# Full attention, first head pair: filler products left out, and its row-maximum scores spread over four PSUM banks instead of two

## The chip, the cores and the metric

The kernel runs on all 8 cores of one Trainium2 chip. A core has five engines that work side by side and meet only in semaphores: TensorE (PE in the rows, its weight loads PEld), VectorE (DVE), ScalarE (ACT), GpSimd (POOL) and SyncE (SP), which here issues DMAs. PE writes to PSUM, eight banks of 128 x 512 fp32 values; DVE and ACT read from there.

The cores share nothing while they run: cores 2b and 2b+1 take batch b and keep different query rows, and nobody waits for a neighbour. The metric is the device time in microseconds (us) of the slowest core. So an edit is worth what it does to whichever core ends last after it.

## The reference, cut to what matters

The input is 4 x 1024 x 128. A first block adds a causal attention and a small linear layer. A second block normalizes the result and adds a full attention with 16 heads of width 8 and a six-layer branch of local attention and feed-forward layers. The change lies in the full attention:

```
q, k = q * cos + rotate_half(q) * sin, k * cos + rotate_half(k) * sin
attn = softmax(einsum('bhqd,bhkd->bhqk', q, k) / sqrt(8))
out = einsum('bhqk,bhkd->bhqd', attn, v)
x = x + out.reshape(B, T, 128) @ w_out.T + b_out + six_layer_branch(xn)
```

## The kernel before, in words

A core goes through phases one after the other: loads, first normalization, causal attention (until about 300 us), second normalization (`norm1_phase`, until about 361 us), full attention (`full_attention_phase`, until about 530 us on core 1), then the six local layers and the output. Between two phases all engines meet.

The full attention treats the 16 heads as 8 pairs, n = 0 to 7, with 640 query rows (`QT` = 5 tiles of 128) and 1024 keys a core. For one pair:

- R1 and C: PE transposes the staged queries (5 transposes) and keys (8) into a shared bank, ACT copies them out (`operand_copied`, L1136).
- F0 to F19 (L1007): twenty 128 x 512 score products, one each for a query tile, a half of the keys and a head. DVE reduces each to a row maximum: D0 to D19 (L1091). The maximum of both halves is MR (L1095).
- MX on POOL (L965, L967) writes the maxima into the staged queries as two extra columns; R2: PE transposes the staged queries again, ACT copies them out.
- S0 to S15 (L1021): the transposed scores, keys on partitions, already less their maximum; ACT takes the exponential of each pair of them (L1126). V0 to V7 (L1033): the product with the values; BK: the result is turned back, DVE divides it (L1099, L1102).

The eight banks of `fa_ps` are given out by hand. Banks 0 to 3 (`S_BANK`) hold the transposed scores S, in two sets of two. Banks 4 and 5 (`G_BANK` + `FA_BANK`, r % 2) hold the scores of F in turn, bank 6 holds R1, C, R2 and BK in turn, bank 7 the value products. Before an F is written, `bank_free` lets PE wait until DVE has reduced what stood in the bank. `fa_before` works out who that is by going through PE's order once.

The order of each engine is written out by hand: `FA_TENSOR`, `FA_SCALAR`, `FA_VECTOR`, `FA_POOL` list pieces with an offset, and `steps` runs cycle c with piece (p, off) for pair c + off. PE treats three pairs in one cycle: S and V of one, F6 to F19 of the next, R1, C, F0 to F5 of the one after. The first cycles are a ramp: F0 to F5 of pair 0 stand in the second cycle from the start; the third has F6 to F19 of pair 0 with R1 and C of pair 1 in between, then F0, F1, F2 of pair 1, R2 of pair 0, F3, F4, F5 of pair 1; and the fourth begins with S0 of pair 0. DVE takes the maxima in the order of pairs: D0 to D19 of pair 0, MR of pair 0, D0 of pair 1 and so on.

During this ramp there is little for PE to do, and the kernel puts filler products there: `keep_busy` (L42 to L47) issues products of a 128 x 128 identity with 256 columns whose result nobody reads. There are 16 at the head of the phase, 4 behind each F of pair 0, 10 ahead of R2 of pair 0 and 8 ahead of S0 of pair 0. They write to bank 0, which is free until S0. The normalization before has fillers of its own.

SP loads the weights of the first two local layers during the pairs, part k once k value products are done. The local phase works from them.

Of the kernel before, what the change touches and what calls it, by code (L numbers as in the profile page):

```python
# [6 lines left out]
BF16 = mybir.dt.bfloat16  # L7
F16 = mybir.dt.float16
FP8 = mybir.dt.float8e4
ALU = mybir.AluOpType  # L10
ACT = mybir.ActivationFunctionType
AX = mybir.AxisListType

P = 128
# [5 lines left out]
QT = 5  # L20
Q_ROWS = QT * P
# [820 lines left out]
def fa_use(piece):  # L842

    if piece[0] == "F":
        return "D" + piece[1:]
    return piece if piece in ("R1", "C", "R2", "BK") else None


def fa_before():

    last, before = {}, {}
    for c in range(FA_FIRST, FA_LAST + 1):
        for piece, off in FA_TENSOR:
            use = fa_use(piece)
            if use and 0 <= c + off < FA_DUOS:
                before[use, c + off] = last.get(FA_BANK[use])
                last[FA_BANK[use]] = (use, c + off)
    return before


# [5 lines left out]
def full_attention_phase(nc, keep):  # L866
# [12 lines left out]
    with ExitStack() as ctx:  # L879
# [10 lines left out]
        znT = m.sb("fa_znT", [P, 2, 3 * P])  # L890
        wout = m.sb("fa_wout", [P, DIM])
        ps = m.ps("fa_ps", [P, 8, 512])
        S_BANK, G_BANK, Z_BANK = 0, 4, 7
        sem = lambda name: m.sem("fa_" + name)
        w_loaded, biased, staged_first, staged, val_staged = sem("w_loaded"), sem("biased"), sem("staged_first"), sem("staged"), sem("val_staged")
        operand_mm = {k: sem(f"operand_mm_{k}") for k in ("R1", "C", "R2")}
# [16 lines left out]
            if value > 0:  # L913
                eng.wait_ge(sem, value)

        def shared(piece):

            return ps[:, G_BANK + FA_BANK[piece], :]

        def stage_parts(eng, n, sides, done):  # L920

# [7 lines left out]
        with nc.Block() as block:  # L929
# [51 lines left out]
            @block.tensor  # L981
            def _(pe):

                def bank_free(n, piece):

                    before = FA_BEFORE[fa_use(piece), n]
                    if before is None:
                        return
                    user, pair = before
                    if user[0] == "D":  # L990
                        pe.wait_ge(reduced, FIRST * pair + int(user[1:]) + 1)
                    elif user == "BK":
                        pe.wait_ge(zn_done, pair + 1)
                    else:
                        pe.wait_ge(operand_copied[user], pair + 1)

                def do(n, slot, piece):
                    s = slot % 2
                    if piece[0] == "F":
                        r = int(piece[1:])  # L1000
                        t, half, k = r // 4, r // 2 % 2, r % 2
                        if r == 0:
                            pe.wait_ge(operand_copied["R1"], n + 1)
                            pe.wait_ge(operand_copied["C"], n + 1)
                        bank_free(n, piece)
                        o = slice(ROWS * k, ROWS * (k + 1))
                        pe.matmul(shared(fa_use(piece)), rows1[s][o, t * P:(t + 1) * P], colT[slot][o, half * HALF_SEQ:(half + 1) * HALF_SEQ],  # L1007
                                  start=True, stop=True).then_inc(f_filled, 1)
                        if n == 0:
                            keep_busy(pe, keep, ps[:, S_BANK], 4)  # L1010
                    elif piece[0] == "S":
                        u = int(piece[1:])
                        j, half = u // 2, u % 2
                        if u == 0:
                            if n == 0:
                                keep_busy(pe, keep, ps[:, S_BANK], 8)
                            pe.wait_ge(operand_copied["R2"], n + 1)
                        at_least(pe, exp_done, ST * n + u - 1)
                        for k in range(2):
                            o = slice(ROWS * k, ROWS * (k + 1))  # L1020
                            last = pe.matmul(ps[:, S_BANK + 2 * (u % 2) + k, 0:HALF_Q], colT[slot][o, j * P:(j + 1) * P],  # L1021
                                             rows2[s][o, half * HALF_Q:(half + 1) * HALF_Q], start=True, stop=True)
                        last.then_inc(st_filled, 1)
                    elif piece[0] == "V":
                        j = int(piece[1:])
                        if j == 0:
                            pe.wait_ge(val_staged, n + 1)
                            at_least(pe, zT_copied, n)
                        pe.wait_ge(exp_done, ST * n + 2 * j + 2)
                        for half in range(2):  # L1030
                            for k in range(2):
                                o = VC * (2 * half + k)
                                last = pe.matmul(ps[o:o + VC, Z_BANK, 0:HALF_Q], val[s][:, j, k, :], prob[:, j % 2, k, half * HALF_Q:(half + 1) * HALF_Q],  # L1033
                                                 start=(j == 0), stop=(j == TILES - 1))
                        last.then_inc(pv_done, 1)
                    elif piece == "BK":
                        pe.wait_ge(zT_copied, n + 1)
                        bank_free(n, piece)
                        for t in range(QT):
                            for half in range(2):  # L1040
                                lo, hi = max(t * P, half * HALF_Q), min((t + 1) * P, (half + 1) * HALF_Q)
                                if lo < hi:
                                    o = slice(2 * VC * half, 2 * VC * (half + 1))
                                    last = pe.matmul(shared(piece)[lo - t * P:hi - t * P, t * 2 * VC:(t + 1) * 2 * VC],
                                                     zT[:, lo - half * HALF_Q:hi - half * HALF_Q], keep.ident[:, o], start=True, stop=True)
                        last.then_inc(back_filled, 1)
                    else:
                        if piece == "R2":
                            if n == 0:
                                keep_busy(pe, keep, ps[:, S_BANK], 10)  # L1050
                            pe.wait_ge(parts_done, n + 1)
                        else:
                            if n == 0:
                                pe.wait_ge(staged_first, len(SPLITS) * (2 if piece == "C" else 1))
                            at_least(pe, staged, STAGED * n)
                        bank_free(n, piece)
                        side = 1 if piece == "C" else 0
                        for t in range(TILES if side else QT):
                            last = pe.transpose(shared(piece).bitcast(BF16)[:, t * P:(t + 1) * P],
                                                stage[:, s, side, t].rearrange("p k c -> p (k c)"), keep.identb[:])  # L1060
                        last.then_inc(operand_mm[piece], 1)

                keep_busy(pe, keep, ps[:, S_BANK], 16)
                steps(pe, do, FA_TENSOR)
                pe.wait_ge(w_loaded, 16)

                pe.wait_ge(zn_done, FA_DUOS)
                for u in range(len(O_GROUPS) + 1):
                    if u < len(O_GROUPS):
                        at_least(pe, o_copied, u - 1)  # L1070
                        for t, tile in enumerate(O_GROUPS[u]):
                            last = pe.transpose(ps[:, S_BANK + u % 2, t * P:(t + 1) * P], keep.y_mid[:, 1 + tile, :], keep.ident[:])
                        last.then_inc(o_t, 1)
                    if u > 0:
                        v = u - 1
                        pe.wait_ge(o_copied, v + 1)
                        at_least(pe, o_add, v - 1)
                        for t in range(len(O_GROUPS[v])):
                            last = pe.matmul(ps[:, S_BANK + 2 + v % 2, t * P:(t + 1) * P], znT[:, v % 2, t * P:(t + 1) * P], wout[:], start=True, stop=True)
                        last.then_inc(o_mm, 1)  # L1080

            @block.vector
            def _(dve):

                def do(n, slot, piece):
                    s = slot % 2
                    if piece[0] == "D":
                        r = int(piece[1:])
                        t, half, k = r // 4, r // 2 % 2, r % 2
                        dve.wait_ge(f_filled, FIRST * n + r + 1)  # L1090
                        dve.tensor_reduce(row_max[:, s, t, k, half:half + 1], shared(piece), AX.X, ALU.max).then_inc(reduced, 1)  # L1091
                    elif piece == "MR":
                        dve.wait_ge(reduced, FIRST * n + FIRST)
                        at_least(dve, parts_done, n - 1)
                        dve.tensor_reduce(max_of[:, s], row_max[:, s], AX.X, ALU.max).then_inc(max_done, 1)  # L1095
                    else:
                        z = shared("BK")[:, 0:QT * 2 * VC].rearrange("p (a c) -> p a c", c=VC)
                        dve.wait_ge(back_filled, n + 1)
                        dve.reciprocal(rden[:, s], z[:, :, L1_HD]).then_inc(rden_done, 1)  # L1099
                        dve.wait_ge(rden_done, n + 1)  # L1100
# [15 lines left out]
            def _(act):  # L1116

                def do(n, slot, piece):
# [13 lines left out]
                    else:  # L1132
                        k = piece[1:]
                        dst = {"R1": rows1[s], "C": colT[slot], "R2": rows2[s]}[k]
                        act.wait_ge(operand_mm[k], n + 1)
                        act.copy(dst[:], shared(k).bitcast(BF16)[:, 0:SEQ if k == "C" else Q_ROWS]).then_inc(operand_copied[k], 1)  # L1136

                steps(act, do, FA_SCALAR)
                for u, tiles in enumerate(O_GROUPS):
# [733 lines left out]
```

## Time and profile before

| what | value |
|---|---|
| median of 3 runs | 1121.35 us (1120.65, 1121.35, 1126.5) |
| the profiled execution | 1119.31 us |
| its span, slowest core (core 1) | 1117.5 us |
| spans of all cores | 1094.9 to 1117.5 us |
| busy on core 1 | PE 89%, DVE 77%, ACT 60%, POOL 37% |
| filler products of this phase (L47, fa_ps) | 114, 25.5 us busy |

The span runs from a core's first instruction to its last; the execution's time is 1.8 us longer than the span of the slowest core. A row of a timeline has start, time of busy union, engine, line, operation, what it writes and reads, a form (for a matmul rows*columns of the array, then the moving operand's size), a count of merged instructions, and in brackets the idle time of the engine before them with what ended it. PEclk is TensorE's granted clock: 1.00 is 2.4 GHz, 0.50 is 1.2 GHz. The busy time of PE is modelled with the latency of a product in it, so 90% busy isn't 90% of its peak.

### The profile page before, as it was taken

Reading aid. Unit: us, or ns where it says so; the run is one execution under the profiler, and the core shown is the slowest. Engines: PE = TensorE matmul, PEld = TensorE weight load, DVE = VectorE, ACT = ScalarE, POOL = GpSimd, SP = SyncE. Lnnn points to the kernel's source line nnn. Section 1 sums busy time; section 2 is a strip of 40 time slices with the busy share of each in tenths; the row PEclk is TensorE's granted clock in tenths of the full one; section 3 lists DMA queues with packets and bytes.
Section 4 is the critical chain, followed back from the end, with each engine's and each line's share of the span. In section 5 each row is a group of like instructions: output and inputs, shape, how many; then the busy total and the mean of one; then the engine's idle time right before and its main releaser. Section 6 shows DMA issues by size and latency. Waiting matters only on the chain. (4 is left out here: it accounts for less than half of the span.)

```text
span 1117.5 us, 34102 instructions; the slowest of 8 cores (1094.9 to 1117.5 us)
## 1 busy us (share of the span) xinstructions
PE 991.7 (89%) x13485; PEld 652.5 (58%) x13485; DVE 860.2 (77%) x1669; ACT 671.7 (60%) x1328; POOL 414.6 (37%) x621
## 2 busy tenths in 40 slices
PE   1799999999966999998789998999999899899974
PEld 0465666666645333433356677667677667676764
DVE  4688888888846468882778798889888888888842
ACT  1465555655522057786546776768677777677653
POOL 2000000000005021213667577676657576666610
PEclk9999999999987589999889999999999999999995
DMA  4000000000000102200122232423333333332210
GB/s 104 1 1 1 1 1 2 1 1 1 1 1 16 58 29 70 70 25 1 48 68 68 54 100 76 119 75 102 87 94 86 92 92 89 86 96 72 56 43 13
DMA packets 47497, 55.89 MB, mean 50 GB/s; under 512 B 12654, under 2 KB 26732, under 8 KB 47340
## 3 DMA queue, kind: packets, MB, share of 16 engines
q1 hardware_dynamic: 47340, 53.71, 17.7%
q8 instruction: 109, 1.79, 0.6%
q14 instruction: 48, 0.39, 0.1%
HBM read 20.91 MB, written 0.33 MB: 19 GB/s over the span
## 5 line engine op out<-in xcount | busy, mean ns | idle before, releaser
L1431 POOL TENSOR_TENSOR lo_rot<-lo_by_cos,lo_by_sin 128x512 f32<-128x512 f32 x120 | 151.6, 1273 | 60.9 <-DVE lo_by_sin L1647 60.8
L1091 DVE TENSOR_REDUCE fa_row_max<-fa_ps 128x1 f32<-128x512 f32 x160 | 104.3, 687 | 34.8 <-PE fa_ps L1007 33.3
L1537 PE MATMUL lo_ps<-lo_wqk,lo_xT 128*128 128x512 f32 x240 | 118.1, 635 | 2.9 <-ACT lo_xT L1719 2.3
L563 ACT ACTIVATE ca_prob<-ca_ps,ca_neg_max 128x256 f32<-128x256 f32 (+7 forms) x128 | 93.8, 738 | 40.5 <-DVE ca_neg_max L509 39.8
L735 POOL TENSOR_SCALAR n_var<-n_meanvar 128x4 f32<-128x4 f32 x2 | 0.5, 226 | 312.2 <-DVE n_meanvar L688 312.2
L1454 POOL TENSOR_TENSOR lo_unit<-lo_rot,lo_rnorm 128x1024 f32<-128x1024 f32 x60 | 112.8, 1900 | 0.0
L1126 ACT ACTIVATE fa_prob<-fa_ps 128x640 f32<-128x640 f32 x128 | 83.9, 713 | 22.1 <-PE fa_ps L1021 18.4
L1645 DVE TENSOR_TENSOR lo_by_cos<-lo_ps,lo_tables 128x512 f32<-128x512 f32 x120 | 80.5, 671 | 21.1 <-ACT lo_square L1723 20.0
L469 PE MATMUL ca_ps<-ident,ca_prob 128*128 128x128 f32 x576 | 86.4, 286 | 7.1 <-DVE ca_prob L525 3.2
L469 PEld LDWEIGHTS ca_ps<-ident,ca_prob 128*128 128x128 f32 x576 | 65.3, 144 | 44.4 <-issue 18.9
L509 DVE TENSOR_REDUCE ca_neg_max<-ca_ps 128x2 f32<-128x256 f32 (+3 forms) x64 | 86.9, 1358 | 2.2
L1537 PEld LDWEIGHTS lo_ps<-lo_wqk,lo_xT 128*128 128x128 f32 x240 | 45.4, 201 | 71.9 <-issue 61.4
L459 PE MATMUL ca_ps<-ca_colT,ca_rowT 64*128 64x512 f32 (+3 forms) x384 | 78.8, 522 | 7.3 <-ACT ca_prob L563 7.1
L1723 ACT ACTIVATE lo_square<-lo_ps 128x512 f32<-128x512 f32 x120 | 68.7, 596 | 23.4 <-PE lo_ps L1537 22.0
L1651 DVE TENSOR_REDUCE lo_sumsq<-lo_square 128x8 f32<-128x512 f32 x120 | 75.7, 673 | 0.0
L516 DVE COPY ca_probT<-ca_ps 128x512 f32<-128x512 f32 x80 | 50.6, 632 | 24.5 <-PE ca_ps L469 24.0
L572 ACT COPY ca_probT<-ca_ps 128x512 f32<-128x512 f32 (+1 forms) x80 | 43.6, 545 | 42.7 <-PE ca_ps L469 42.7
L481 PE MATMUL ca_ps<-ca_probT,ca_val 128*64 128x256 f32 (+1 forms) x640 | 67.5, 361 | 1.4 <-DVE ca_probT L516 0.9
L1547 PEld LDWEIGHTS lo_ps<-ident,lo_unit 128*128 128x128 f32 x480 | 54.9, 141 | 21.3 <-issue 18.2
L1547 PE MATMUL lo_ps<-ident,lo_unit 128*128 128x128 f32 x480 | 62.4, 273 | 4.2 <-POOL lo_unit L1454 2.4
L1588 PE MATMUL lo_ps<-lo_vblocks,lo_probT 64*32 64x64 f32 x3840 | 48.1, 225 | 18.9 <-issue 18.9
L1542 PE MATMUL lo_ps<-lo_wv,lo_xT 128*128 128x512 f32 x120 | 63.1, 607 | 1.0 <-issue 1.0
(179 smaller groups left out, 2237.0 us busy)
## 6 DMA issues: line engine op xcount, KB each, us to landing
lo_vblocks<-lo_vrows SPq DMA_DIRECT2D x180, 128.0 KB, 2.4
lo_vblocks<-lo_vrows SPq DMA_DIRECT2D x120, 64.0 KB, 2.1
lo_wqk<-in_Wqk SPq DMA_DIRECT2D x48, 128.0 KB, 3.0
lo_wv<-in_Wv SPq DMA_DIRECT2D x24, 128.0 KB, 2.8
lo_wo<-in_Wo SPq DMA_DIRECT2D x24, 128.0 KB, 2.5
lo_w<-in_W SPq DMA_DIRECT2D x12, 170.5 KB
l_wqkv<-in_l_w SPq DMA_DIRECT2D x3, 512.0 KB, 10.9
ff_shifted<-y_mid SPq DMA_DIRECT2D x30, 31.8 KB
```

The source lines that it names most:

```text
L459: last = pe.matmul(sc[:, h, k:e], rowT[par][r, t * P:(t + 1) * P], colT[par][r, k:e], start=True, stop=True)
L469: last = pe.transpose(ps[:, T_BANK + g % 2, k * P:(k + 1) * P], prob[:, (TILES * n + t) % 3, h, j * P:(j + 1) * P], keep.ident[:])
L509: dve.tensor_reduce(neg_max[:, t, :], sc[:, :, 0:(t + 1) * P], AX.X, ALU.max, negate=True).then_inc(max_done, 1)
L563: last = act.activation(prob[:, (TILES * n + t) % 3, h, 0:(t + 1) * P], sc[:, h, 0:(t + 1) * P], ACT.Exp, bias=neg_max[:, t, h:h + 1], acc ...
L1091: dve.tensor_reduce(row_max[:, s, t, k, half:half + 1], shared(piece), AX.X, ALU.max).then_inc(reduced, 1)
L1126: act.activation(prob[:, j % 2, :, half * HALF_Q:(half + 1) * HALF_Q], ps[:, S_BANK + 2 * (u % 2):S_BANK + 2 * (u % 2) + 2, 0:HALF_Q], ACT ...
L1431: pool.tensor_tensor(rot[:, g].rearrange("p h d -> p (h d)"), by_cos[:, g], by_sin[:, g], ALU.add).then_inc(rot_done[g], 1)
L1454: pool.tensor_tensor(unit[:, a:b].rearrange("p c h d -> p (c h) d"), rot[:, a:b].rearrange("p c h d -> p (c h) d"), rnorm[:, s, 8 * a:8 * ...
L1537: pe.matmul(bank, tokens, wqk[ls][:, col:col + 512], start=True, stop=True).then_inc(qk_mm[c], 1)
L1547: last = pe.transpose(bank[:, j * P:(j + 1) * P], c[:, j * P:(j + 1) * P], keep.ident[:])
L1645: dve.tensor_tensor(oc, src, table(0, 0, LOC_HD), ALU.mult).then_inc(rot_parts[g], 1)
L1651: dve.tensor_reduce(sumsq[:, s, 8 * g:8 * g + 8], square[:, g].rearrange("p (h d) -> p h d", d=LOC_HD), AX.X, ALU.add).then_inc(sumsq_done ...
```

## The change

The three `keep_busy` calls for pair 0 go: 4 behind each of the twenty F, 8 ahead of S0, 10 ahead of R2. The 16 at the head of the phase stay. And the bank of an F now depends on the pair: for pair 0 it is r % 4, one of the banks 0 to 3 that S uses later; for all other pairs it is bank 4 or 5 as before. `fa_before` works out the waits with the new banks. The other hunks only hand the pair's number to `shared`.

```diff
+def fa_bank(use, n):
+
+    if n == 0 and use[0] == "D":
+        return int(use[1:]) % 4
+    return 4 + FA_BANK[use]
...
-                before[use, c + off] = last.get(FA_BANK[use])
-                last[FA_BANK[use]] = (use, c + off)
+                bank = fa_bank(use, c + off)
+                before[use, c + off] = last.get(bank)
+                last[bank] = (use, c + off)
...
-        S_BANK, G_BANK, Z_BANK = 0, 4, 7
+        S_BANK, Z_BANK = 0, 7
...
-        def shared(piece):
+        def shared(piece, n):
 
-            return ps[:, G_BANK + FA_BANK[piece], :]
+            return ps[:, fa_bank(piece, n), :]
...
                                   start=True, stop=True).then_inc(f_filled, 1)
-                        if n == 0:
-                            keep_busy(pe, keep, ps[:, S_BANK], 4)
...
                         if u == 0:
-                            if n == 0:
-                                keep_busy(pe, keep, ps[:, S_BANK], 8)
                             pe.wait_ge(operand_copied["R2"], n + 1)
...
                         if piece == "R2":
-                            if n == 0:
-                                keep_busy(pe, keep, ps[:, S_BANK], 10)
                             pe.wait_ge(parts_done, n + 1)
```

## Rows read from the trace of the kernel before

**Rows 1.** The page of core 1: its span, the granted clock in 40 slices.
```profile
span 1117.5 us, 34102 instructions; the slowest of 8 cores (1094.9 to 1117.5 us)
...
PEclk9999999999987589999889999999999999999995
```

**Rows 2.** Spans and mean granted clock of three cores.
```profile
core 1: 1117.5 us, clock 0.953
...
core 3: 1096.7 us, clock 0.975
...
core 7: 1097.8 us, clock 0.975
```

**Rows 3.** Stretches of core 1, then core 3: length, busy PE, PEld, DVE, ACT, POOL, PEclk, DMA.
```profile
367.70:401.60 33.90, 33.11 (x125) 13.71 (x123) 15.23 (x23) 1.71 (x2) 0.67 (x3) 0.50 0.01 3
...
365.00:388.40 23.40, 22.12 (x142) 11.34 (x143) 17.75 (x27) 2.40 (x3) 2.95 (x15) 1.00 0.13 44
```

**Rows 4.** Timeline of core 3 (clock 1.00): F0 of pair 0, later one round.
```profile
365.02 0.37 PE L1007 MATMUL fa_ps<-fa_colT,fa_rows 64*128 64x512 bf16 x1 [1.19 <-ACT fa_colT L1136]
...
370.18 0.39 PE L1007 MATMUL fa_ps<-fa_colT,fa_rows 64*128 64x512 bf16 x1
...
370.49 0.61 PE L47 MATMUL fa_ps<-identb 128*128 128x256 bf16 x4
370.60 0.69 DVE L1091 TENSOR_REDUCE fa_row_max<-fa_ps 128x1 f32<-128x512 f32 x1 [0.17 <-PE fa_ps L1007]
...
371.04 0.39 PE L1007 MATMUL fa_ps<-fa_colT,fa_rows 64*128 64x512 bf16 x1
```

**Rows 5.** Timeline of core 1 (clock 0.50): the same round.
```profile
371.45 0.61 PE L1007 MATMUL fa_ps<-fa_colT,fa_rows 64*128 64x512 bf16 x1
...
371.99 1.04 PE L47 MATMUL fa_ps<-identb 128*128 128x256 bf16 x4
372.10 0.69 DVE L1091 TENSOR_REDUCE fa_row_max<-fa_ps 128x1 f32<-128x512 f32 x1 [0.81 <-PE fa_ps L1007]
...
372.96 0.61 PE L1007 MATMUL fa_ps<-fa_colT,fa_rows 64*128 64x512 bf16 x1
```

**Rows 6.** Timeline of core 1: F0 and D0, D19, MR, POOL, fillers, R2, copy, S0.
```profile
366.36 0.37 PE L1007 MATMUL fa_ps<-fa_colT,fa_rows 64*128 64x512 bf16 x1 [1.19 <-ACT fa_colT L1136]
...
366.77 0.69 DVE L1091 TENSOR_REDUCE fa_row_max<-fa_ps 128x1 f32<-128x512 f32 x1 [3.43 <-PE fa_ps L1007]
...
396.08 0.69 DVE L1091 TENSOR_REDUCE fa_row_max<-fa_ps 128x1 f32<-128x512 f32 x1 [0.81 <-PE fa_ps L1007]
396.81 0.17 DVE L1095 TENSOR_REDUCE fa_max_of<-fa_row_max 128x10 f32<-128x20 f32 x1
...
397.43 0.23 POOL L967 TENSOR_TENSOR fa_stage<-fa_max_of,fa_stage 128x10 bf16<-128x10 f32 x1
...
398.88 2.32 PE L47 MATMUL fa_ps<-identb 128*128 128x256 bf16 x10
...
400.99 0.74 PE L1059 MATMUL fa_ps<-identb,fa_stage 128*128 128x128 bf16 x5
...
401.77 0.69 ACT L1136 COPY fa_rows<-fa_ps 128x640 bf16<-128x640 bf16 x1 [8.22 <-PE fa_ps L1059]
...
404.16 0.31 PE L1021 MATMUL fa_ps<-fa_rows,fa_colT 64*128 64x320 bf16 x2
```

**Rows 7.** Timeline of core 3: S0, and five D that find their scores ready.
```profile
388.40 0.31 PE L1021 MATMUL fa_ps<-fa_rows,fa_colT 64*128 64x320 bf16 x2
...
388.96 3.08 DVE L1091 TENSOR_REDUCE fa_row_max<-fa_ps 128x1 f32<-128x512 f32 x5 [0.72 <-PE fa_ps L1007]
```

**Rows 8.** Stretches: pairs and head of local layers on core 1; that head on core 3.
```profile
430.00:440.00 10.00, 9.92 (x98) 4.06 (x97) 8.66 (x17) 8.13 (x14) 3.37 (x16) 1.00 0.28 78
533.40:538.20 4.80, 4.80 (x6) 2.17 (x7) 1.73 (x4) 1.19 (x2) 0.59 (x1) 0.50 0.00 0
...
516.70:520.20 3.50, 3.50 (x5) 1.51 (x6) 1.08 (x3) 0.66 (x2) 0.00 (x0) 0.53 0.00 0
```

More of the change, by code:

```diff
@@ L1006, in do @@
                         o = slice(ROWS * k, ROWS * (k + 1))
-                        pe.matmul(shared(fa_use(piece)), rows1[s][o, t * P:(t + 1) * P], colT[slot][o, half * HALF_SEQ:(half + 1) * HALF_SEQ],
+                        pe.matmul(shared(fa_use(piece), n), rows1[s][o, t * P:(t + 1) * P], colT[slot][o, half * HALF_SEQ:(half + 1) * HALF_SEQ],
                                   start=True, stop=True).then_inc(f_filled, 1)
-                        if n == 0:
-                            keep_busy(pe, keep, ps[:, S_BANK], 4)
                     elif piece[0] == "S":
@@ L1043, in do @@
                                     o = slice(2 * VC * half, 2 * VC * (half + 1))
-                                    last = pe.matmul(shared(piece)[lo - t * P:hi - t * P, t * 2 * VC:(t + 1) * 2 * VC],
+                                    last = pe.matmul(shared(piece, n)[lo - t * P:hi - t * P, t * 2 * VC:(t + 1) * 2 * VC],
                                                      zT[:, lo - half * HALF_Q:hi - half * HALF_Q], keep.ident[:, o], start=True, stop=True)
@@ L1058, in do @@
                         for t in range(TILES if side else QT):
-                            last = pe.transpose(shared(piece).bitcast(BF16)[:, t * P:(t + 1) * P],
+                            last = pe.transpose(shared(piece, n).bitcast(BF16)[:, t * P:(t + 1) * P],
                                                 stage[:, s, side, t].rearrange("p k c -> p (k c)"), keep.identb[:])
@@ L1090, in do @@
                         dve.wait_ge(f_filled, FIRST * n + r + 1)
-                        dve.tensor_reduce(row_max[:, s, t, k, half:half + 1], shared(piece), AX.X, ALU.max).then_inc(reduced, 1)
+                        dve.tensor_reduce(row_max[:, s, t, k, half:half + 1], shared(piece, n), AX.X, ALU.max).then_inc(reduced, 1)
                     elif piece == "MR":
@@ L1096, in do @@
                     else:
-                        z = shared("BK")[:, 0:QT * 2 * VC].rearrange("p (a c) -> p a c", c=VC)
+                        z = shared("BK", n)[:, 0:QT * 2 * VC].rearrange("p (a c) -> p a c", c=VC)
                         dve.wait_ge(back_filled, n + 1)
@@ L1135, in do @@
                         act.wait_ge(operand_mm[k], n + 1)
-                        act.copy(dst[:], shared(k).bitcast(BF16)[:, 0:SEQ if k == "C" else Q_ROWS]).then_inc(operand_copied[k], 1)
+                        act.copy(dst[:], shared(k, n).bitcast(BF16)[:, 0:SEQ if k == "C" else Q_ROWS]).then_inc(operand_copied[k], 1)
                 steps(act, do, FA_SCALAR)
```

## The prediction

> **What bounds the kernel now.** The metric is the slowest core, and the cores wait for nobody, so I read the list of cores first: core 1 needs 1117.5 us at a mean clock of 0.953, cores 3 and 7 need 1096.7 and 1097.8 at 0.975 [rows 2]. The program is the same on each, so 20.8 us lie between core 1 and core 3 that no instruction explains. The second view is the page's row of the clock: beside the end of the run, the one deep hole is its fourteenth slice, at 0.5, about 363 to 391 us [rows 1]. There the full attention takes the row maxima of its first pair.
>
> The table of stretches shows the hole exactly: core 1 stands at 0.50 for 33.9 us, with PE busy in 33.11 of them and DVE in 15.23 only; on core 3 the clock is 1.00 from F0 to S0, 23.4 us, and PE is again the busiest with 22.12 [rows 3]. What PE does there is mostly filler. The timeline shows a round at full clock: F, four fillers, next F 0.86 us later (370.18 to 371.04), DVE idle 0.17 us ahead of its 0.69 us reduction [rows 4]. At half clock F takes 0.61 instead of 0.39, the fillers 1.04 instead of 0.61, and the next F comes after 1.51 us (371.45 to 372.96), with DVE idle 0.81 us [rows 5]. So PE with its fillers sets the pace of the ramp on all cores, and on core 1 it does so at half speed.
>
> From F0 to S0, core 1 needs 404.16 - 366.36 = 37.80 us [rows 6] and core 3 388.40 - 365.02 = 23.38 us [rows 4, 7]. The difference, 14.4, is the larger part of the 20.8 us. From S0 to the end, core 1 needs 1117.5 - 404.16 = 713.3 us and core 3 1096.7 - 388.40 = 708.3 us [rows 2, 6, 7]: 5.0 us, in later phases. The last 1.4 is that core 1 reaches F0 later.
>
> **The change, part by part**, as times after F0 on core 1.
>
> *Fillers behind F, 80 products.* Without them an F is followed by the next F whose bank is free. Two limits are left. One is DVE: five reductions that find their scores ready take 3.08 us together [rows 7], the last of them 0.69 [rows 4], so they start every (3.08 - 0.69) / 4 = 0.60 us. The other is the loop through a bank.
>
> *Four banks instead of two.* F of a bank follows the start of the reduction that frees it by 0.86 us (372.10 to 372.96), and that bank's reduction follows F by 0.65 (371.45 to 372.10), at half clock [rows 5]. Through two banks that allows a reduction every 1.51 / 2 = 0.76 us, through four every 0.38. So two banks would bound, and four leave it to DVE at 0.60: worth 20 x 0.16 = 3 us if the clock is low. R1 and C of pair 1, which PE does between these F, would be noticed if they held DVE up; four banks have up to three filled ahead, 1.8 us of work for DVE, and five transposes take 0.74 us at half clock [rows 6], so I cost them at nothing, at 1 us if that cover is gone.
>
> D0 starts 0.41 us after F0 [rows 6], D19 then at 0.41 + 19 x 0.60 = 11.8; MR follows D19's start by 0.73 (396.08 to 396.81): 12.5. Bounds of the pitch: 0.60, and 0.69 if no two reductions overlap; that end adds 1.7 us.
>
> *The 10 fillers ahead of R2* took 398.88 to 400.99, 2.1 us at half clock [rows 6]. What is late next is POOL: its second step ends at 397.43 + 0.23, 0.85 us after MR's start, so 13.4. PE also has F0, F1 and F2 of pair 1 ahead of R2 in its order. F0 and F1 now have banks 4 and 5 for themselves and wait for nobody; F2 waits for D0 of pair 1, which follows MR. I take R2 at 13.9; at the latest at 12.5 + (398.88 - 396.81) = 14.6. The copy starts 0.78 us after R2 and takes 0.69 (401.77): 15.4.
>
> *The 8 fillers ahead of S0* stood beside F3 to F5 of pair 1 and the copy; what remains ahead of S0 is that copy and F5, which waits for D3 of pair 1: 12.7 + 3 x 0.60 = 14.5 for its start, 0.75 to F5, so 15.3. S0 at 15.5. Nothing else queues on the new waits: S0 wants banks 0 and 1, and R2 already stands behind all twenty maxima. SP's weight loads and POOL's staging are counted from pieces of the pairs and move forward with them.
>
> Core 1 so gains 37.80 - 15.5 = 22.3 us, core 3 23.38 - 15.5 = 7.9. Bounds on core 1: 19.9 (pitch 0.69, R2 at the latest) and 22.6 (copy 0.48 after R2, as at full clock).
>
> *What the clock does without fillers* is the price. In the ramp PE is then left with an F every 0.60 us, and the trace of before has no such stretch. I expect half clock on all cores before S0. The ramp as costed bears it, being DVE's. But the pairs don't: there PE is busy 9.92 of 10 us at full clock [rows 8]. At half clock an F takes 0.61 for 0.39, 1.56 times [rows 4, 5], so each us at half clock loses up to 0.56 / 1.56 = 0.36. How long would it stay? The nearest rows are the dense start of the local layers: half clock for 4.8 us on core 1, for most of 3.5 on core 3, until it rises [rows 8]. Six us cost 6 x 0.36 = 2.2; I take 2.0. Lower bound 0 (the exponentials set the pace meanwhile, or the clock holds). Upper bound: as long as core 1's 33.9 us [rows 3], 12.2 us.
>
> The Trainium skill, TensorE: Matmul & The Clock Gate, section "Why this matters for your kernels", speaks against the change: keep TensorE continuously busy, without idle gaps between bursts, or the clock returns to its lower level. By it the fillers should stay. This trace agrees in part only: core 1's PE was busy 33.11 of 33.90 us, fillers included, and stayed at 0.50 [rows 3].
>
> *Later phases.* Core 1's extra 5.0 us after S0 belong, as far as rows go, to where clock drops fall (at the local head 4.8 us at half clock against 3.5 [rows 8]), and that is dealt anew. With core 7's 1097.8, whose ramp is like core 3's, giving 1097.8 - 7.9 + 2.0 = 1091.9, and core 1 at 1097.2 with its old tail and 1092.2 with core 3's, I take 2.0 us off core 1's.
>
> **Sum.** Span 1117.5 - 22.3 + 2.0 - 2.0 = 1095.2. The execution's own time was 1119.31, 1.8 above its span: 1097.0. The median of the runs, 1121.35, lies 2.0 above that execution: 1099 us, 2.0% less than before.
>
> **Rivals.**
> (a) *Slow return of the clock.* All cores enter the pairs at half clock and stay there as long as core 1 did in the fillers: 12.2 us instead of 2.0, so 1109. For it: there a PE at full load didn't lift the clock. Against it: pairs at half clock leave PE no gap, while the filler rounds had some.
> (b) *No price.* The clock holds or returns at once, and the slow tail goes: 1117.5 - 22.3 - 5.0 = 1090.2, with both additions 1094. Against it: nothing but F is left for PE.
> (c) *The pairs run at half clock throughout.* The mechanism is the drop in the ramp, its place everything from S0 to the dense local head at 533.40, 129.2 us [rows 6, 8]: 129.2 x 0.56 = 72 us, so 1121.35 - 22.3 + 72 = 1171. It decides from 22.3 / 0.36 = 62 us at half clock on. [...] For it: core 1's 33.9 us at 0.50 [rows 3]. Against it: both local heads rise within 5 us of dense work [rows 8].
> (d) *The hole moves.* The clock drops to half somewhere behind S0 for as long as now, on some core, and the slowest core stays within 0.5%: 1119.
>
> **How the numbers follow.** Forecast 0.74 (own range 1093 to 1105), (a) 0.12, (b) 0.06, (c) 0.04, (d) 0.04. Of about 1121, 0.5% is 5.6 us, roughly what a measurement here tells from no change. Forecast, (a) and (b) are faster by more: 0.92. (d) is the same: 0.04. (c) is slower: 0.04. The range 1092 to 1109 takes in (b), the bounds of the ramp, 19.9 and 22.6, and the price up to (a).
>
> **What would show it.** In the changed profile: reductions of pair 0 every 0.60 us with DVE without idle time; F0 to S0 about 15.5 us and alike on all cores, whatever their clock; PEclk at 0.5 in that stretch on all of them, up to some 6 us behind S0; spans of the cores closer together, the slowest near 1095. The forecast is wrong if F0 to S0 exceeds 18 us, if DVE idles between the maxima, if the half clock lasts through the first pair's S and V, or if the slowest core is slow for another reason behind S0.

## The result and the profile after

The changed kernel takes 1101.27 us (median of 5 runs, lowest 1099.88), the kernel before beside it 1120.65 (median of 5). The ratio is 0.9829 with a 95% interval of 0.9810 to 0.9848: 1.7% faster. The forecast was 1099 us, in a range from 1092 to 1109. The profiled execution took 1100.56 us. In some executions of either kernel one or more cores stand at a granted clock of about 0.81 for long stretches and end later, so all ratios here compare the executions without much of that, while a median can lie above them.

The page of the slowest core, now core 6, and four rows of the list of cores (compare [rows 1, 2]):

```profile
span 1098.8 us, 33906 instructions; the slowest of 8 cores (1089.0 to 1098.8 us)
...
PEclk9899999999987799998989999999999999999986
```

```profile
core 1: 1091.4 us, clock 0.957
...
core 3: 1091.9 us, clock 0.960
...
core 6: 1098.8 us, clock 0.960
core 7: 1089.0 us, clock 0.961
```

The spans of the cores lie 9.8 us apart instead of 22.6. The 5 in the row of the clock has become a 7. Core 1 gained 26.1 us against [rows 2], core 3 only 4.8, core 7 8.8. What ended last before has gained most, and another core ends last.

The timeline of core 6 through the ramp, in the columns of [rows 4 to 7]: F0, the twenty maxima, MR, F2 of pair 1, R2, F3 and F4, the copy, D3 and its followers, then F5 and S0 at the same time.

```profile
367.82 0.61 PE L1015 MATMUL fa_ps<-fa_colT,fa_rows 64*128 64x512 bf16 x4 [1.19 <-ACT fa_colT L1138]
...
368.23 12.05 DVE L1093 TENSOR_REDUCE fa_row_max<-fa_ps 128x1 f32<-128x512 f32 x20 [3.42 <-PE fa_ps L1015]
...
380.31 0.17 DVE L1097 TENSOR_REDUCE fa_max_of<-fa_row_max 128x10 f32<-128x20 f32 x1
...
381.14 0.61 PE L1015 MATMUL fa_ps<-fa_colT,fa_rows 64*128 64x512 bf16 x1 [1.61 <-DVE fa_row_max L1093]
...
381.68 0.72 PE L1061 MATMUL fa_ps<-identb,fa_stage 128*128 128x128 bf16 x5
...
382.33 0.81 PE L1015 MATMUL fa_ps<-fa_colT,fa_rows 64*128 64x512 bf16 x2
382.43 0.69 ACT L1138 COPY fa_rows<-fa_ps 128x640 bf16<-128x640 bf16 x1 [3.66 <-PE fa_ps L1061]
...
382.97 2.08 DVE L1093 TENSOR_REDUCE fa_row_max<-fa_ps 128x1 f32<-128x512 f32 x3 [0.50 <-PE fa_ps L1015]
...
383.72 0.61 PE L1015 MATMUL fa_ps<-fa_colT,fa_rows 64*128 64x512 bf16 x1 [0.58 <-DVE fa_row_max L1093]
383.72 0.87 PE L1025 MATMUL fa_ps<-fa_rows,fa_colT 64*128 64x320 bf16 x2
```

All twenty reductions stand in one row of 12.05 us: DVE has no idle time between them, where [rows 5] show 0.81 us ahead of each. F0 to S0 is 15.90 us here and 15.90 or 15.91 on every core. Before it was 23.4 us on cores 3, 4 and 7, 24.9 on 0 and 2, 32.2 on 6 and 37.8 on 1 and 5.

Stretches of core 6 (columns of [rows 3]): the ramp, the time behind S0 until the clock rises, the rest of the first pair, and a later drop.

```profile
369.20:383.70 14.50, 12.05 (x39) 3.44 (x38) 13.87 (x25) 2.40 (x3) 1.86 (x10) 0.50 0.07 13
383.80:389.50 5.70, 5.70 (x28) 1.23 (x28) 4.33 (x7) 3.06 (x5) 1.44 (x7) 0.50 0.00 0
389.70:395.90 6.20, 6.03 (x63) 2.26 (x65) 5.69 (x9) 5.28 (x9) 0.00 (x0) 1.00 0.26 66
...
550.10:556.70 6.60, 5.31 (x39) 2.51 (x39) 1.84 (x4) 1.88 (x5) 3.33 (x2) 0.50 0.06 14
```

The clock falls to 0.50 1.3 to 1.7 us behind F0, on all eight cores, and is back 5.8 to 6.3 us behind S0. In the ramp DVE is busy 13.87 of 14.50 us, so it bounds that stretch; behind S0 PE is busy without a gap, so there the low clock costs. MR of pair 1 ends this stretch in the order of the maxima:

```profile
395.94 0.17 DVE L1097 TENSOR_REDUCE fa_max_of<-fa_row_max 128x10 f32<-128x20 f32 x1
```

From S0 to it are 12.22 us (12.22 to 12.39 on all cores). Before they were 10.31 or 10.32 on all cores; on core 3 from the S0 of [rows 7] to this row of the trace before:

```profile
398.72 0.17 DVE L1095 TENSOR_REDUCE fa_max_of<-fa_row_max 128x10 f32<-128x20 f32 x1
```

So the price that the forecast put at 2.0 us is 1.9 to 2.1. What it is made of, and what each half of the change is worth, needed experiments.

### The profile page after: what moved, and what is told of

It reads as the page before. It is cut to its first block and busy times, and to the rows that moved or that the text cites. A ratio compares the mean times of both kernels' runs of the same rounds, so it can differ in the third digit from the quotient of the medians.

```text
span 1098.8 us, 33906 instructions; the slowest of 8 cores (1089.0 to 1098.8 us)
## 1 busy us (share of the span) xinstructions
PE 975.9 (89%) x13387; PEld 646.5 (59%) x13387; DVE 858.7 (78%) x1669; ACT 672.1 (61%) x1328; POOL 415.5 (38%) x621
## 5 line engine op out<-in xcount | busy, mean ns | idle before, releaser
L1539 PE MATMUL lo_ps<-lo_wqk,lo_xT 128*128 128x512 f32 x240 | 115.0, 619 | 3.3 <-ACT lo_xT L1721 2.3
L1590 PE MATMUL lo_ps<-lo_vblocks,lo_probT 64*32 64x64 f32 x3840 | 51.5, 226 | 18.3 <-issue 18.2
L1015 PE MATMUL fa_ps<-fa_colT,fa_rows 64*128 64x512 bf16 x160 | 57.0, 423 | 6.6 <-DVE fa_row_max L1093 4.7
```

The lines of the kernel that those rows point to most:

```text
L1539: pe.matmul(bank, tokens, wqk[ls][:, col:col + 512], start=True, stop=True).then_inc(qk_mm[c], 1)
```

## The experiments

**One half of the change: no fillers, two banks.** The F of pair 0 go to banks 4 and 5 again.

```diff
     if n == 0 and use[0] == "D":
-        return int(use[1:]) % 4
+        return 4 + FA_BANK[use]
```

> The changed kernel with one part undone: pair 0's F go back to two banks (4 and 5); the fillers stay out. Theory (two limits, DVE and the loop through a bank): in the changed kernel an F starts 0.74 us after the reduction that frees its bank and at half clock the reduction follows F by about 0.65, so two banks allow one every 0.70 us against 0.60 of DVE alone. Expected: the twenty reductions take about 14 us instead of 12.05, DVE idles about 0.1 us ahead of each, F0 to S0 about 17.8 us instead of 15.90 on every core, slowest core about 2 us later, 1103. The prediction on record said a reduction every 0.76, 3 us more. Rival (the bank part does nothing, the gain is the fillers' alone): 15.9 us again. Second rival (the clock stays at 1.00 in this slower ramp): the loop is then 0.58 us, DVE bounds, 15.9 us.

Measured: 1105.05 us, ratio 0.983 (0.976 to 0.990). F0 to S0 is 18.94 to 18.97 us on the eight cores, and D0 to D19 take 15.10 instead of 12.05. DVE on core 0:

```profile
369.81 9.63 DVE L1093 TENSOR_REDUCE fa_row_max<-fa_ps 128x1 f32<-128x512 f32 x14 [3.43 <-PE fa_ps L1015]
...
379.93 2.08 DVE L1093 TENSOR_REDUCE fa_row_max<-fa_ps 128x1 f32<-128x512 f32 x3 [0.50 <-PE fa_ps L1015]
...
382.83 2.08 DVE L1093 TENSOR_REDUCE fa_row_max<-fa_ps 128x1 f32<-128x512 f32 x3 [0.82 <-PE fa_ps L1015]
```

Between the interruptions the reductions come every 0.69 to 0.70 us on average, so two banks just fail to hide the loop at this clock. And twice DVE stands idle, 0.50 and 0.82 us, while PE transposes R1 and C of pair 1: only two banks are filled ahead. Against starts every 0.60 us, the 17 other steps make 1.55 us and the two interruptions 1.5, together the 3.05 us that four banks save.

**The other half: four banks, with the fillers.** All 98 go back, into bank 7.

```diff
                                   start=True, stop=True).then_inc(f_filled, 1)
+                        if n == 0:
+                            keep_busy(pe, keep, ps[:, Z_BANK], 4)
...
                         if u == 0:
+                            if n == 0:
+                                keep_busy(pe, keep, ps[:, Z_BANK], 8)
...
                         if piece == "R2":
+                            if n == 0:
+                                keep_busy(pe, keep, ps[:, Z_BANK], 10)
```

> The other part undone: the 98 fillers of pair 0 return (into bank 7, since banks 0 to 3 now hold scores); the four banks stay. Theory (fillers set the pace of the ramp): an F with four fillers is 0.66 us of pure PE work at full clock and 1.28 at half, and with four banks nothing waits for DVE any more, so F0 to S0 becomes about 19.5 us where the clock holds and about 33 us where it has fallen and doesn't return; slowest core 1105 if the gapless filling lifts the clock soon, 1115 if it doesn't. Rival (the banks do it all, fillers are hidden once DVE has four): 15.9 us and 1101.

Measured: 1123.01 us, ratio 0.9995 (0.9952 to 1.0037). F0 to S0 is 37.80, 32.20 or 23.39 us, as before to within 0.01 us. A round and the ramp of core 5:

```profile
371.19 0.61 PE L1015 MATMUL fa_ps<-fa_colT,fa_rows 64*128 64x512 bf16 x1
...
371.73 1.04 PE L47 MATMUL fa_ps<-identb 128*128 128x256 bf16 x4
371.84 0.69 DVE L1099 TENSOR_REDUCE fa_row_max<-fa_ps 128x1 f32<-128x512 f32 x1 [0.81 <-PE fa_ps L1015]
...
372.70 0.61 PE L1015 MATMUL fa_ps<-fa_colT,fa_rows 64*128 64x512 bf16 x1
```

```profile
367.50:401.40 33.90, 33.11 (x125) 13.69 (x126) 15.29 (x23) 1.70 (x2) 0.68 (x3) 0.50 0.02 5
```

The four banks alone are worth nothing. No F of pair 0 waits for a bank; an F with its four fillers takes PE 0.86 us at full and 1.51 us at half clock by itself, with four banks as with two. My expectation, 19.5 and 33 us, missed this: it took the round as 0.66 and 1.28 us. So the 1.51 us between two F in [rows 5] is the fillers' time, and nothing can be read from it about the loop through a bank.

**Fillers that leave DVE alone, in three sizes.** These kernels keep four banks and put k fillers behind each F of pair 0, into bank 7, and some into the other gaps of the ramp: 8 after R1, 10 after C, 8, 2 and 2 after F1, F3, F4 of pair 1. The question is whether the clock can be kept at 1.00, and at what pace.

```diff
+FA_FILL = {(1, 1): 8, (1, 3): 2, (1, 4): 2}
...
+                        if n == 0 or (n, r) in FA_FILL:
+                            keep_busy(pe, keep, ps[:, Z_BANK], FA_FILL.get((n, r), 3))
...
                         last.then_inc(operand_mm[piece], 1)
+                        if n == 0 and piece != "R2":
+                            keep_busy(pe, keep, ps[:, Z_BANK], 8 if piece == "R1" else 10)
```

First k = 3:

> The changed kernel with fillers only where PE would wait anyway (into bank 7): 8 behind R1 and 10 behind C of pair 0, 3 behind each F of pair 0, 8 behind F1 of pair 1, 2 behind F3 and F4 of pair 1. Theory (the half clock costs 2 us behind S0 and nothing ahead of it): PEclk stays 1.00 from the head of the phase into the pairs, reductions of pair 0 still come every 0.60 us, F0 to S0 15.5 to 15.9 us, and MR of pair 1 follows S0 by 10.3 us as in the kernel before instead of 12.3; every core ends about 2 us earlier than in the changed kernel, about 1099. Rival (those 2 us are DVE's lag at S0, not the clock): 12.3 us from S0 to MR again and no gain. Second rival (three fillers hold PE back as four did): reductions every 0.66 us or more, 1 to 3 us slower than the changed kernel.

Measured: 1108.52 us (lowest run 1097.09), ratio 0.9798 (0.9734 to 0.9862), the profiled execution 1099.15. The ramp of core 6, one round, S0 and MR of pair 1:

```profile
366.50:385.50 19.00, 18.98 (x115) 8.56 (x115) 16.63 (x26) 2.40 (x3) 1.69 (x9) 1.00 0.24 70
```

```profile
367.26 0.39 PE L1016 MATMUL fa_ps<-fa_colT,fa_rows 64*128 64x512 bf16 x1
...
367.57 0.50 PE L47 MATMUL fa_ps<-identb 128*128 128x256 bf16 x3
...
368.01 0.39 PE L1016 MATMUL fa_ps<-fa_colT,fa_rows 64*128 64x512 bf16 x1
...
385.59 0.52 PE L1028 MATMUL fa_ps<-fa_rows,fa_colT 64*128 64x320 bf16 x2
...
396.37 0.17 DVE L1102 TENSOR_REDUCE fa_max_of<-fa_row_max 128x10 f32<-128x20 f32 x1
```

The clock is 1.00 through the ramp, on all cores, and S0 to MR falls to 10.78 us. But a round takes 0.75 us (367.26 to 368.01), so PE sets the pace again: F0 to S0 is 19.07. With 0.86 for four fillers and 0.75 for three, a filler costs 0.107 and a round without any 0.43, so that k = 1 should lie below DVE's 0.60, k = 2 just above. That was tried next, together with k = 0 and with three banks. The times of these four runs scatter widely, so I read their rows and lean little on their times.

One filler:

> As the kernel that kept the clock with three fillers behind each F of pair 0, but with one. There a round took 0.75 us: three fillers at 0.107 and 0.43 for F with the two changes between F and fillers. With one it is 0.54, below DVE's 0.60. Theory (the clock is worth 1.5 us behind S0 and some 4 us in where the next drops fall): if PEclk stays 1.00, reductions come every 0.60 us, F0 to S0 15.9 us, S0 to MR of pair 1 10.8 us, S0 to the end 705 to 709 us on most cores, half clock at the local head for 3.4 us and not 10.2; slowest core about 1094, 6 us under the changed kernel. If the lighter ramp lets the clock fall, it is the changed kernel again: 12.3 us to MR, 709 to 716 to the end, 1101. Rival (the short tails of the three-filler kernel were chance): clock at 1.00 in the ramp, and yet tails of 709 to 716.

Measured: 1106.38 us (lowest 1098.98), ratio 0.977 (0.9689 to 0.985). Core 5:

```profile
368.32 12.05 DVE L1098 TENSOR_REDUCE fa_row_max<-fa_ps 128x1 f32<-128x512 f32 x20 [3.44 <-PE fa_ps L1016]
...
383.23 0.52 PE L1028 MATMUL fa_ps<-fa_rows,fa_colT 64*128 64x320 bf16 x2
...
394.00 0.17 DVE L1102 TENSOR_REDUCE fa_max_of<-fa_row_max 128x10 f32<-128x20 f32 x1
```

The maxima run at DVE's own pace, 12.05 us, F0 to S0 is 15.32, S0 to MR 10.77. So it is on cores 0 to 5, where the clock stays at 1.00. Cores 6 and 7 came to F0 at 0.81 and fell to 0.50 some 6 us behind it; F0 to S0 took them 21.1 us. Core 6 in that stretch, with PE busy throughout:

```profile
383.90:397.30 13.40, 13.40 (x49) 4.98 (x48) 9.03 (x15) 2.05 (x3) 0.93 (x6) 0.50 0.00 0
```

Two fillers:

> The same with two fillers behind each F of pair 0. A round of PE takes 0.43 + 2 x 0.107 = 0.65 us, just above DVE's 0.60. Theory: clock 1.00 from the head of the phase to the pairs, F0 to S0 about 17 us, S0 to MR of pair 1 10.8 us, S0 to the end 705 to 709 us on most cores; slowest core about 1095. Rival (tails by chance): tails of 709 to 716 and 1101.

Measured: 1108.55 us (lowest 1097.04), ratio 0.9763 (0.9677 to 0.9849). Core 5:

```profile
369.90 0.39 PE L1016 MATMUL fa_ps<-fa_colT,fa_rows 64*128 64x512 bf16 x1
...
370.22 0.39 PE L47 MATMUL fa_ps<-identb 128*128 128x256 bf16 x2
...
370.55 0.39 PE L1016 MATMUL fa_ps<-fa_colT,fa_rows 64*128 64x512 bf16 x1
```

A round takes 0.65 us, D0 to D19 13.64 and F0 to S0 16.91: just above DVE's pace, 1.6 us dearer than one filler.

None behind the F of pair 0, the gaps filled:

> The same with none behind F of pair 0: only the waits ahead of F0 (8 and 10) and around R2 (8, 2, 2) are filled. Theory (the F alone, one every 0.60 us, are what lets the clock fall): PEclk falls all the same, one step later than in the changed kernel, some 5 us behind F0 instead of 1.3, F0 to S0 15.9 us, then as the changed kernel, 12.3 us from S0 to MR and about 1101. Rival (the waits for ACT's copies ahead of F0 make it fall): the clock stays 1.00 and S0 to MR is 10.8 us, slowest core near 1095.

Measured: 1117.0 us, ratio 0.9871 (0.9721 to 1.002): unclear as a time, but its rows are the cleanest measure of the price. The clock fell on all cores about 5 us behind F0, so filling the waits ahead of F0 only delays the drop. On four of them it was back before S0, on the other four 8.7 to 8.8 us behind it. Core 0 around S0, then core 1 from S0 on, each with its S0 and the MR that follows:

```profile
369.60:379.60 10.00, 9.77 (x40) 3.85 (x40) 9.72 (x17) 1.72 (x3) 0.68 (x3) 0.50 0.00 0
379.80:381.00 1.20, 1.20 (x8) 0.43 (x8) 1.00 (x2) 0.47 (x1) 1.20 (x7) 1.00 0.00 0
```

```profile
380.87 0.52 PE L1028 MATMUL fa_ps<-fa_rows,fa_colT 64*128 64x320 bf16 x2
...
391.64 0.17 DVE L1102 TENSOR_REDUCE fa_max_of<-fa_row_max 128x10 f32<-128x20 f32 x1
```

```profile
380.50:389.10 8.60, 8.39 (x47) 2.30 (x46) 6.10 (x10) 4.01 (x6) 0.73 (x4) 0.50 0.06 18
```

```profile
380.50 0.44 PE L1028 MATMUL fa_ps<-fa_rows,fa_colT 64*128 64x320 bf16 x1
...
393.81 0.17 DVE L1102 TENSOR_REDUCE fa_max_of<-fa_row_max 128x10 f32<-128x20 f32 x1
```

S0 to MR takes 10.77 us with the clock up and 13.31 with 8.7 us at half: one program in one execution, 2.54 us for the clock alone, 0.29 per us. Ahead of S0 the drop cost these four cores another 0.77 us: F0 to S0 is 16.81 or 16.82 there, 16.04 to 16.06 on the other four.

Three banks, no fillers:

```diff
     if n == 0 and use[0] == "D":
-        return int(use[1:]) % 4
+        return int(use[1:]) % 3
```

> The changed kernel with pair 0's F over three banks (0 to 2) instead of four. Theory: at half clock the loop through a bank is 1.39 us, so three allow a reduction every 0.46 us, and DVE bounds with 0.60; only where R1 and C of pair 1 stand between the F could three be short. Expected: twenty reductions in 12.05 to 12.5 us instead of 13.9 plus 1.2 with two banks; F0 to S0 15.9 to 16.4 us, slowest core as in the changed kernel, 1101. Rival (each bank counts): halfway between two and four, 13.6 us.

Measured: 1113.03 us (two runs), ratio 0.985 (0.9759 to 0.9942). Core 0:

```profile
365.88 10.45 DVE L1093 TENSOR_REDUCE fa_row_max<-fa_ps 128x1 f32<-128x512 f32 x17 [3.43 <-PE fa_ps L1015]
...
376.55 1.89 DVE L1093 TENSOR_REDUCE fa_row_max<-fa_ps 128x1 f32<-128x512 f32 x3 [0.23 <-PE fa_ps L1015]
```

One idle of 0.23 us, D0 to D19 in 12.56, F0 to S0 in 16.41: the third bank brings most of what two lacked, the fourth the last 0.5 us. The clock came back 5.4 and 5.8 us behind S0 on cores 4 and 6, with 12.09 and 12.21 us from S0 to MR, but only 8.7 to 8.8 us behind it on the other six, with 13.31 to 13.35. So the price of the half clock isn't fixed at 2 us.

**The changed kernel twice more, and one filler once more.** The kernels are those above. The changed kernel ran first beside two banks, the returned fillers and k = 3, then beside one filler.

> The changed kernel itself, beside the three others on the same chip. Both theories: about 1101 us, F0 to S0 15.9 us on every core, half clock from about 1.5 us behind F0 to about 6 us behind S0. If the drop of the clock depends on chance, some core differs.

Measured: 1101.56 us, ratio 0.9797 (0.9749 to 0.9845), F0 to S0 15.90, S0 to MR 12.2 to 12.4.

> The changed kernel beside it. Both theories: about 1101 us, F0 to S0 15.9 us, half clock in the ramp on all cores, 12.2 to 12.4 us from S0 to MR of pair 1, tails of 709 to 718 us.

Measured: 1104.97 us (lowest 1099.76), ratio 0.9843 (0.9792 to 0.9894), F0 to S0 15.90, the profiled execution 1101.18.

> One filler behind each F of pair 0 and the waits around filled, once more, beside the changed kernel, since the earlier runs fell into a stretch of lowered clocks on several cores. From the six cores whose clock stood at 1.00 in the ramp there: F0 to S0 15.32 us, S0 to MR of pair 1 10.78, tails of 702 to 709 us on the two cores with an undisturbed end. Theory (the clock kept through the ramp is worth 0.6 us ahead of S0, 1.5 behind it, and some 4 us at the local head and after): all cores at 1.00 in the ramp, half clock at the local head for 3.4 us, spans of 1078 to 1093 us, slowest about 1092, 8 to 9 us under the changed kernel. Rival (only the 2 us around S0 are real, the tails chance): 1099.

Measured: 1095.04 us (lowest 1093.52), ratio 0.9794 (0.9721 to 0.9866), the profiled execution 1095.19. Its slowest core, core 1:

```profile
core 1: 1093.4 us, clock 0.971
```

```profile
366.00:381.20 15.20, 14.63 (x75) 5.96 (x74) 14.86 (x26) 2.40 (x3) 1.76 (x10) 1.00 0.23 75
```

```profile
366.95 0.39 PE L1016 MATMUL fa_ps<-fa_colT,fa_rows 64*128 64x512 bf16 x1
...
367.27 0.28 PE L47 MATMUL fa_ps<-identb 128*128 128x256 bf16 x1
...
367.49 0.39 PE L1016 MATMUL fa_ps<-fa_colT,fa_rows 64*128 64x512 bf16 x1
```

A round takes 0.54 us while banks are free, then DVE's 0.60 sets the pace; the clock stays at 1.00 on all eight cores and F0 to S0 is 15.31 or 15.32. This is the best version found: the median is some 6 us under the changed kernel's 1101.27 and 10 under its run beside it. The intervals of the ratios overlap, so the times don't settle the size; the rows settle a part of it, 0.6 us less in the ramp and 1.5 less from S0 to MR on every core. Two banks with the clock kept at 1.00 were not run, so what the third and fourth bank are worth there is not shown.

## Why the prediction was right, and where it was not

The sum was made for core 1; the core that ended last is core 6, 1098.8 us against 1095.2, 3.6 more.

- *PE with its fillers bounds the ramp; without them DVE does, at 0.60 us a maximum.* Right. 20 in 12.05 us, MR at 12.49 us after F0 (forecast 12.5), without idle time on DVE.
- *R2 at 13.9, the copy's end at 15.4.* They came at 13.86 and 15.30.
- *S0 at 15.5.* It came at 15.90, and the mis-sized term is D3 of pair 1, taken at 14.5. Its F3 stands behind R2 in PE's order. DVE so waits 0.50 us (the bracket at 382.97), D3 starts 15.15 after F0, and F5, with S0 behind it, follows 0.75 later. I had costed POOL and the copy behind R2, but not the F queued behind it. With one filler and the clock at 1.00, S0 came at 15.32.
- *Two banks would cost 3 us.* The size is right (18.95 - 15.90 = 3.05), its reason is not. The 0.86 us from a reduction to the next F in [rows 5] was the fillers' time, as the kernel with banks and fillers shows, and R1 and C do interrupt DVE when only two banks are filled ahead. That the size came out is luck. Leaving out the fillers is the larger part, and the banks count only after it: up to S0, banks alone are worth 0, fillers alone 18.85 of 37.80 us on core 1 and 4.4 of 23.4 on core 3, both 21.9 and 7.5.
- *Half clock on all cores in the ramp, back within about 6 us of S0.* Right on all eight, 5.8 to 6.3 us. In the kernels with three banks and with gaps filled it took up to 8.8 us, so the estimate from the local heads holds for this kernel, not as a rule.
- *Its price, 2.0.* It measured 1.9 to 2.1 in sum, by two terms of which I had one, so that the sum came out is luck. Where the clock is kept, S0 to MR takes 10.77 us, 0.45 more than before, because DVE enters the pairs with a larger backlog: by S0 it had started six maxima of pair 1 before, five now, and the seventh, D6, starts 1.03 us behind S0 (core 1, one filler) instead of 0.56 [rows 7]; the later ones keep that lag. The clock adds 1.45 to 1.6, about 0.25 us per us at half clock, and 0.29 in the kernel whose cores differ. The 0.36 taken from an F alone was too much; that not all of the time behind S0 is PE's fits this, with DVE busy 4.33 of 5.70 us, but was not tried.
- *2.0 us off the later phases.* Missed. From S0 to the end core 6 needs 715.1 us, and the eight cores 712.9 on average, against 710.3 before: 2.6 more, the price and a little beyond it, with nothing won back. The forecast had 713.3 from S0 to the end, price and gain in it, so core 6's tail makes 1.8 of the 3.6 us. The rest is F0, 1.46 later on core 6 than on core 1 before, and the 0.40 of S0.
- *2.0 from the execution to the median.* It was 0.7 here, 1.3 less. Together with the 3.6 too few in the span, that makes the 2.3 us by which 1099 lay under 1101.27.

Of the rivals, (a) falls: behind S0 the clock stood at half for about 6 us, not for the 33.9 that core 1 had spent in the fillers before. (c) falls by the same rows, and (d) because the cores lie closer together and the slowest is 18.7 us faster. (b), the clock holds, did not happen, but the kernel with one filler makes it happen. Its 1095.04 us is near (b)'s 1094 partly by chance: its span is 1093.4 against 1090.2, and what made up for it is that its median lies no higher than the profiled execution.

The Trainium skill, TensorE: Matmul & The Clock Gate, section "Why this matters for your kernels", advises to keep TensorE busy without long idle gaps, since otherwise the clock goes down. The runs agree in one half: with one to three fillers and filled gaps the clock stayed at 1.00 on every core that came to the ramp at 1.00, and a ramp at the same pace is 2 us cheaper up to MR of pair 1. In the other half the measurement decides: with four fillers PE was busy 33.11 of 33.90 us at 0.50 on core 1, and much the same on core 5, and 14.4 us a core hung on that; leaving the fillers out gained more than the clock cost.

What stays open is the later part. From the first weights product of the local head to the end, the cores need 581.6 us on average in the changed kernel, 581.4 before, and 578.5 to 578.8 with three or one fillers. The changed kernel shows a stretch at 0.50 there that may be part of it (the 6.6 us at 550.1 in the rows above, 6.8 on seven of the cores; with one or three fillers such a dip lasts 3.4 us at most), but before it was 3.4 on six cores, so this is not shown. The length of the drop at the local head itself, 10.2 us on some cores and 3.4 on others in the run with one filler, shows no relation to their time to the end. Why a ramp of 16 us changes drops 170 us later was not found.

## What to carry to other kernels

A filler product is free only while the real product and its fillers together stay under the pace of the engine that bounds the stage; measure that round, since above it every filler costs its full time, 0.107 us at full clock here and 0.21 at half (ten in 2.1 us in [rows 6]). Give the loop through PSUM as many banks as keep the bounding engine fed over the interruptions in TensorE's order too, and judge them only once the other limit is gone: with the fillers in place they were worth nothing here. With a metric of the slowest core, read the clock of that core's worst stage first: here an edit worth 7.5 us up to S0 on the fastest cores was worth 21.9 on the ones that counted.

## What the hardware showed that was not expected

- What a filler round costs: by the rounds of four, three, two and one filler (0.86, 0.75, 0.65, 0.54 us), a filler adds 0.107 us at full clock and 0.43 remain for the F, though in the rows a filler shows as part of 0.61 for four and F as 0.39. Busy times of such rows have latency in them and can't be added up to a round; starts can.
- A busy engine did not bring the clock back for a long time: 33.9 us at 0.50 with PE busy 33.11, on core 1 and much the same on core 5 of the kernel before, and on six cores when the fillers were put back. Core 6 before shows that it can come back in the same rounds, after 20.5 us; why there and not on the others the rows don't show:

```profile
364.20:384.50 20.30, 20.30 (x73) 7.63 (x70) 9.38 (x14) 0.69 (x1) 0.00 (x0) 0.50 0.01 3
384.70:394.80 10.10, 8.84 (x63) 4.92 (x62) 7.37 (x12) 1.70 (x2) 2.90 (x15) 1.00 0.01 2
```

- One filler behind each F, with PE busy 14.63 of 15.20 us, kept the clock at 1.00 on all eight cores in the last run, and did not on the two cores that came to F0 at 0.81.
- Without fillers, the eight cores behaved alike, to 0.02 us from F0 to S0, where the same cores had differed by 14.4 us.
